# Attention weights read from a PSUM bank of their own, and weighing in pieces of two chunks

**Trace summary.** One profiled execution on the slowest core, in us unless ns is written; L12 is line 12 of the kernel. 1 busy time (PEld: TensorE's weight loads), 2 busy tenths in 40 slices (PEclk: granted clock), 3 DMA queues, 4 the chain that ended last, 5 costly groups with the idle time before them and its releaser, 6 DMA issues. The chain is left out here.

```text
span 7099.8 us, 82385 instructions
## 1 busy us (share of the span) xinstructions
PE 4541.7 (64%) x22100; PEld 3450.5 (49%) x22100; DVE 3866.9 (54%) x9224; ACT 3572.3 (50%) x9073; POOL 3997.8 (56%) x3964
## 2 busy tenths in 40 slices
PE   5444355445576367656777895777895777895443
PEld 3444233323454245454555784555794555673332
DVE  7222232245676367666777445777545777663233
ACT  3334133234454345365666565665575666555554
POOL 0666566647773677536666226766225666215665
PEclk6555566667777677787788997888897888997666
DMA  1111233333442444346667226667326666423333
GB/s 58 54 50 50 61 96 94 90 94 107 117 112 63 115 112 118 76 146 196 197 196 191 75 84 197 196 197 193 86 80 190 196 196 195 113 88 116 92 92 90
DMA packets 395658, 864.23 MB, mean 122 GB/s; under 512 B 93353, under 2 KB 203851, under 8 KB 391763
## 3 DMA queue, kind: packets, MB, share of 16 engines
q0 software_dynamic: 209680, 608.73, 31.8%
q1 hardware_dynamic: 177296, 246.02, 10.5%
q10 hardware_dynamic: 8243, 4.30, 0.2%
HBM read 743.33 MB, written 115.44 MB: 121 GB/s over the span
## 5 line engine op out<-in xcount | busy, mean ns | idle before, releaser
L757 POOL DMA_INDIRECT ring<-tab_kv,idx_i x1044 | 1095.1, 1049 | 540.2 <-issue 289.7
L757 POOL DMA_INDIRECT ring<-tab_z,src_i x880 | 973.0, 1106 | 338.8 <-issue 264.2
L1014 DVE TENSOR_TENSOR acc<-acc,pp 128x264 f32 x1576 | 666.6, 423 | 752.9 <-PE pp L828 136.6
L1189 PE MATMUL pp<-ring,oh 128*128 128x256 f32 x1760 | 610.7, 502 | 626.1 <-issue 319.3
L828 PE MATMUL pp<-ring,scratch 128*128 128x264 f32 x1760 | 668.0, 519 | 382.9 <-DVE acc L1014 141.5
L1323 DVE TENSOR_TENSOR acc<-acc,pp 128x256 f32 x880 | 370.2, 421 | 883.4 <-remote 258.1
L1189 PEld LDWEIGHTS pp<-ring,oh 128*128 128x128 f32 x1760 | 414.8, 251 | 822.6 <-issue 664.4
L828 PE MATMUL pp<-ring,X 128*128 128x264 f32 x2088 | 706.0, 471 | 132.2 <-DVE acc L1014 93.0
L785 PE MATMUL pq<-Qs,oht 128*128 x4176 | 618.5, 307 | 119.1 <-DVE X L927 50.4
L856 ACT ACTIVATE oht<-oht,part_c 128x1024 bf16<-128x1024 bf16 x284 | 323.5, 1139 | 665.2 <-DMA oht<-lo_row_s 376.8
L828 PEld LDWEIGHTS pp<-ring,scratch 128*128 128x128 f32 x1760 | 389.7, 247 | 549.7 <-issue 311.7
(11 more groups left out here) (363 smaller groups left out, 9385.6 us busy)
## 6 DMA issues: line engine op xcount, KB each, us to landing
oht<-lo_row_p SPq DMA_DIRECT2D x174, 256.0 KB
oht<-lo_row_s SPq DMA_DIRECT2D x110, 256.0 KB
drow<-in_dst SPq DMA_DIRECT2D x25, 1024.0 KB
tab_h<-hs SPq DMA_DIRECT2D x25, 1024.0 KB, 4.4
tab_kv<-X SPq DMA_DIRECT2D x50, 396.0 KB, 2.7
tab_kv<-X SPq DMA_DIRECT2D x50, 384.0 KB, 3.4
ring<-tab_kv,idx_i POOLq DMA_INDIRECT x1044
ring<-tab_z,src_i POOLq DMA_INDIRECT x880
```

What stands on the lines that cost most here:

```text
L757: nc.gpsimd.indirect_dma_start(out=one(w, c, 0, row), out_offset=None, in_=table, in_offset=bass.IndirectOffsetOnAxis(ap=idx[:, w * WC + c ...
L1014: nc.vector.tensor_tensor(a, a, pp[(w * NU + p) % NB][:, 0:W8], ALU.add).then_inc(s_acc, 1)
L1189: last = nc.tensor.matmul(bank[:, c * D:(c + 1) * D], oh[:, b, 2 * k + c, :], ring[:, b, k, c, :], start=True, stop=True)
```

**Timings so far.**

| what | value |
|---|---|
| time, median of 3 | 7101.94 us (7093.28 to 7115.99) |
| profiled execution: its time, its span | 7101.93 us, 7099.8 us |
| busy PE, DVE, ACT, POOL | 4541.7, 3866.9, 3572.3, 3997.8 us |
| gathers of the four-head layers, `ring<-tab_z` | 880, mean 1106 ns, median 947 ns, first starts at 1547.5 us, last at 2959.8 us |
| gathers of the eight-head layers, `tab_kv` | 1392 from 3192.8 to 6063.9 us |
| 150 us windows of a four-head layer (2400 to 2850 us) | 100 to 101 gathers |
| 150 us windows of an eight-head layer (3300 to 3900 us) | 98 or 99 gathers |
| L1006, weighing, 128x1024 | 481 times, mean 1217 ns |
| L1006, weighing, 128x512 | 87 times, mean 684 ns |
| DVE busy in 100 us of 3400 to 3900 us | 75.4 to 78.2 us |

**Task.**

```python
# four heads, two layers
e = jax.nn.leaky_relu(el[src] + er[dst], negative_slope=NEG_SLOPE)
e_max = jax.ops.segment_max(e, dst, num_segments=n)
ex = jnp.exp(e - e_max[dst])
denom = jax.ops.segment_sum(ex, dst, num_segments=n)
alpha = ex / denom[dst]
msg = z[src] * alpha[:, :, None]
out = jax.ops.segment_sum(msg, dst, num_segments=n)
...
# eight heads, three layers
scores = jnp.sum(q_dst * kt, axis=-1) / scale
...
e = jnp.exp(scores - m[dst])
w = e / (s[dst] + 1e-10)
agg = jax.ops.segment_sum(V[src] * w[..., None], dst, num_segments=N)
```

**Modification.** In the four-head layers `ex_t` moves to a PSUM bank of its own, `px`, and the aggregation has five banks in place of six. Weighing reads the exponentials from that bank and no longer from ScalarE's copy in the ring (the copy stays, since the aggregation sums it), and W3 stands ahead of D3, so that the bank is read before it is written anew. In the eight-head layers each of W0, W1 and W2 becomes two pieces of two chunks, V and W, of which only W signals TensorE, and V0 alone stands ahead of P6: the second piece of the first quad and S0 now follow P6.

```diff
-    ORDER_V_DOTS = order("W0 S0 P6 R0 W1 P7 S1 t D1 A0 R1 D2 A1 W2 D3 A2 S2 W3 R2 A3 S3 A4 R3 A5")
-    ORDER_V_SUMS = order("W0 P12 P13 W1 P14 P15 W2 t D1 A0 A1 D2 A2 A3 D3 W3 A4 A5 B A6 A7 A8 A9 A10 A11 L")
+    ORDER_V_DOTS = order("V0 P6 W0 S0 R0 V1 P7 W1 S1 t D1 A0 R1 V2 D2 A1 W2 D3 A2 S2 W3 R2 A3 S3 A4 R3 A5")
+    ORDER_V_SUMS = order("W0 P12 P13 W1 P14 P15 W2 t D1 A0 A1 D2 A2 W3 A3 D3 A4 A5 B A6 A7 A8 A9 A10 A11 L")
...
-        NU, NB = WC // UC, 3 if dots else 6
+        NU, NB = WC // UC, 3 if dots else 5
...
-            sc_t, diff, ex_t = pc[:, 0:P], pc[:, P:2 * P], pc[:, 2 * P:3 * P]
+            px = pc if dots else s.ps("px", [P, 512])
+            sc_t, diff, ex_t = pc[:, 0:P], pc[:, P:2 * P], px[:, 2 * P:3 * P]
...
-                    def weigh(w, q):
-                        if q == 0:
+                    def weigh(w, c0, c1):
+                        if c0 == 0:
                             e.wait_ge(s_ex, w + 1)
-                        c1 = 4 * q + (2 if dots and q == NQ - 1 else 4)
-                        v = span(w, 4 * q, c1, 0, D).rearrange("p c (h x) -> p c h x", h=heads)
-                        ex = span(w, 4 * q, c1, D, D + heads)
-                        nc.vector.tensor_tensor(v, v, bc(ex, 3, D // heads), ALU.mult).then_inc(s_m, 1)
+                        v = span(w, c0, c1, 0, D).rearrange("p c (h x) -> p c h x", h=heads)
+                        ex = span(w, c0, c1, D, D + heads) if dots else ex_t.rearrange("p (h c) -> p c h", h=HD)[:, c0:c1, 0:heads]
+                        return nc.vector.tensor_tensor(v, v, bc(ex, 3, D // heads), ALU.mult)
...
+                            elif kind == "V" and b >= 0:
+                                weigh(b, 4 * p, 4 * p + 2)
                             elif kind == "W" and b >= 0 and p < quads(b):
-                                weigh(b, p)
+                                if not dots:
+                                    weigh(b, 4 * p, 4 * p + 4).then_inc(s_m, 1)
+                                elif p == NQ - 1:
+                                    weigh(b, 4 * p, 4 * p + 2).then_inc(s_m, 1)
+                                else:
+                                    weigh(b, 4 * p + 2, 4 * p + 4).then_inc(s_m, 1)
```

**Predicted.** The prediction took GpSimd's gathers to bound the four-head layers and a loop through ScalarE's own share and VectorE's P6 the eight-head layers: 7102 - 100 + 150 = 7152 us, with 7010 to 7240 us in 8 of 10 cases.

**After the run.** Slower: a run takes 1.0% more time than it did.

The changed kernel takes 7180.4 us (median of 7 runs, 7161.43 to 7192.91) against 7106.58 us for the kernel before (8 runs, 7093.28 to 7116.39): ratio 1.0103, 95% interval 1.0088 to 1.0118, so about 73 us slower. The time lies in the range by luck: the sum behind it had -100 us for the four-head layers, which cost 41, and +150 us for the eight-head layers, which cost about 32, and the two errors cancelled.

A forecast was written before the change was run, and what follows sets the result against it.

The forecast's parts named there:

- Gathers freed: Four-head layers: weighings reading both operands from SBUF delay gathers; reading from PSUM should end delays worth 140 us.
- GpSimd stays the limit: Four-head layers: an undelayed GpSimd round of 20.0 us still exceeds the compute engines' 17.8 us; gain taken as 100 us.
- the missing sixth bank: Four-head layers: one fewer aggregation bank takes some of the gain; no separate size given, included in the -100 us.
- the waits for row broadcasts: Four-head layers: these waits take some of the gain; no separate size given, included in the -100 us.
- Eight-head layers, +150 us: Eight-head layers: +2.0 us a round, +174 us over 87 rounds, taken as +150 us because other waits absorb part.
- The moved work: Eight-head layers: half of W0 (0.6 us) and S0 (1.2 us) now fall behind P6's wait, lengthening the loop each round.
- The small term: Eight-head layers: splitting W1 and W2 into pieces adds 0.15 us each per round.
- The rival: P6's wait off the loop: eight-head cost only 30 us, four-head gain 130 us, 7002 us; over 0.3% faster, chance 0.27.

**Why the time was right and the sum behind it wrong.**

The main cause of the 73 us is that the four-head layers lost their short rounds: the compute engines (VectorE, TensorE and ScalarE) needed about 24 us a round (the distance of two rescales of `acc`) instead of often under 19, and GpSimd, whose gathers had become faster, had to wait for them. With the four-head part alone the kernel took 1.0058 times as long, 41 us. The rest, some 32 us by 1.0103 / 1.0058 (16 to 48 by the intervals), belongs to the eight-head layers; the added instructions of the multiplies in two pieces, run by themselves, measured 17 us of it (1 to 33). The time was predicted well by luck, since the errors of the two parts cancelled.

**Gathers freed: the mechanism was right.** The prediction read from one long gather (1.94 us beside 0.95) that a weighing with both operands in SBUF holds up a gather that starts inside it, and that an operand from PSUM would not. The mean gather fell from 1106 to 960 ns, 128 us in all against 140 predicted. Before, 173 of the 880 gathers took over 1.1 us, and 170 of these start inside a weighing; with the exponentials in PSUM 170 gathers start inside a weighing, and none of them took over 0.96 us. For the harmlessness of an add that reads PSUM the prediction showed a gather that had begun 0.43 us before the add, which proves nothing; but 151 gathers before start inside such an add, and none took over 0.96 us. The Trainium skill, SBUF — State Buffer, "SBUF: two separate sides", says that a VectorE instruction with two SBUF inputs and a GpSimd operation that reads SBUF exclude each other for the whole instruction, and that the one that starts first holds up the other. By that rule the long multiplies delay the gathers and the PSUM read ends it, and both traces agree. The other way round they don't: 57 multiplies before start inside a running gather and took 1.21 to 1.23 us like the rest, and there the measurement decides.

**"GpSimd stays the limit", -100 us: this step failed.** The prediction compared an undelayed round of GpSimd, 20.0 us, with 17.8 us for the compute engines, and took the second as theirs in the changed kernel too. The layers became 41 us slower. GpSimd's waits for a free ring slot grew from 25.5 to 99.9 us in a stretch of 500 us. The 17.8 us was no misreading of the kernel before: there 23 of 48 rounds with gathers took under 19 us (the mean of 23.0 and 22.6 us a round in the two layers comes from rounds of 23 us and from five of over 30). But with the change none of the 48 took less than 21.3 us, and the layers ran at 639.1 / 27 = 23.7 and 634.0 / 27 = 23.5 us a round. A pace read from the kernel before was carried over to a kernel whose order and operands the change had altered.

**What made the rounds longer.** Each of two edits does it by itself. Moving the fourth weighing step ahead of the last maximum scan, with nothing else changed, measured 1.0071, and no round under 19.6 us; the prediction had left this cost out. At five banks the same move is the difference between 0.9989 and 1.0104. There the next round's first weighing waited for ScalarE's copy of the exponentials (109.4 us in 22 waits, 600 us of a layer). The read from PSUM gave back 33 us of it. But with the weighing step put back and TensorE waiting for it, the PSUM read still measured 1.0079, with no round under 21.1 us. The prediction had named the missing sixth bank as a cost: five banks alone measured 0.9989, so at the old order it is none. Its other cost, the waits for row broadcasts, was small at most: five slots for the broadcast rows, which took away ScalarE's wait for them altogether, left 1.0045 of 1.0058.

What stays open is the mechanism that sets these rounds at about 24 us. The kernels with the PSUM read and three slots for the broadcast rows share a slower aggregation product on TensorE: the median of a record, 1650 to 2200 us, is 490 ns before and 647 in the change, in these lines:

```profile
L828 PE MATMUL pp<-ring,scratch x743: 386/490/809, 1651.4 to 2199.8; 128*128 128x264 f32 x186
```
```profile
L829 PE MATMUL pp<-ring,scratch x722: 386/647/810, 1649.8 to 2200.0; 128*128 128x264 f32 x181
```

The granted clock of six windows of 150 us in these layers is 0.70 to 0.77 of full speed before and 0.68 to 0.71 after. But with five slots the median was 498 ns and the ratio still 1.0045, and with the early weighing step and the SBUF read it was 490 ns at 1.0071 and 1.0104. So a slower product isn't the cause of the long rounds in all of these kernels, and isn't shown to be it in any.

**Eight-head layers, +150 us: right in sign, nearly five times too large.** Two terms were summed (they come to 2.1 us a round, not 2.0), and the large one was wrong. The moved work (half of the first weighing step, W0, and the first scoring step, S0, 1.8 us a round) was put on the loop in full. With the move and one quad in pieces the kernel measured 0.9995, so it costs nothing measurable. The prediction read the chain wrongly: it took the wait ahead of P6, an add to `acc`, for a wait on ScalarE's own share of the weighing in that round. P6 adds a unit of the window before, and needs the own share of the round before. The trace had shown it. The two own shares before the wait of 3.54 us that the prediction built on:

```profile
3579.52 3.49 ACT L877 ACTIVATE H<-H 128x32 f32<-128x32 f32 x16
...
3599.68 3.49 ACT L877 ACTIVATE H<-H 128x32 f32<-128x32 f32 x16
...
3604.73 0.43 DVE L1014 TENSOR_TENSOR acc<-acc,pp 128x264 f32 x1 [3.54 <-remote]
```

The one that P6 needs is the first; it ended at 3583.0 us, 18 us before the wait began, and what ended the wait the profile doesn't name. In another round P6 starts without a wait, ahead of the own share of its round:

```profile
4659.89 0.42 DVE L1014 TENSOR_TENSOR acc<-acc,pp 128x264 f32 x1
...
4660.09 3.48 ACT L877 ACTIVATE H<-H 128x32 f32<-128x32 f32 x16
```

VectorE's waits have several places in a round, and they trade: with the work moved, P6 to the next rescale took 6.00 us in place of 4.08, but the sum of the waits ahead of three adds (the third and the fifth of a round, and P6) rose only from 5.31 to 5.71 us. A round after the change, with P6 at 3659.83:

```profile
3655.53 0.43 DVE L1014 TENSOR_TENSOR acc<-acc,pp 128x264 f32 x1 [2.72 <-PE pp L829]
...
3657.34 0.68 DVE L1006 TENSOR_TENSOR ring<-ring 128x512 f32<-128x512 f32 x1
3659.83 0.43 DVE L1014 TENSOR_TENSOR acc<-acc,pp 128x264 f32 x1 [1.80 <-PE pp L829]
3660.17 0.68 DVE L1006 TENSOR_TENSOR ring<-ring 128x512 f32<-128x512 f32 x1
3660.78 1.21 DVE L928 TENSOR_TENSOR X<-ring,pq 128x1024 f32<-128x1024 f32 x1
```

The small term was the pieces, and it was sized by the wrong measure. The durations (0.68 us twice against 1.22) differ by 0.15 us, but back to back the next instruction starts before the last one's time is over: 0.60 us after the start of a piece (0.61 from 3660.17 to 3660.78 above), 1.135 us after that of a whole multiply. So a split adds 0.07 us, three splits 0.21 us a round, 18 us over 87 rounds; VectorE's busy time rose by 22.6 us. With the pieces and nothing else moved behind P6 the kernel took 1.0024 times as long, 17 us (1 to 33 by the interval), and the three layers took 34.5 us longer between rescales in the one profiled execution. That is about half of what the eight-head part cost by the ratios, or more by the span; the intervals are too wide to say what the other half is.

**The rival.** The strongest way to a faster kernel asked for two things at once. One of them came (moved work is taken up by VectorE's idle time, the eight-head layers cost about 32 us); the other, the four-head gain of 130 us in full, did not.

**What to carry to other kernels.**

A busy engine with almost no waits is the limit of the kernel before; what the other engines would need without it has to be known for the changed kernel, not for the old one. Look at the length of every round and not at the mean: a mean of 23 us was made of rounds of 17 and of 60. In a fixed order of steps, count the waits of all places in a round: work moved behind one wait is often paid by another that shrinks, while added instructions are not. Price an added instruction by the distance between starts, not by durations that overlap. A safety condition that forces a step to another place (here the fourth weighing ahead of the scan) has a price that belongs in the sum.

**What was new about the hardware.**

- In these traces a gather of GpSimd is held back when it starts inside a two-operand SBUF multiply, until about its end: 1.94 us where the multiply had started 0.09 us earlier. Some shorter instructions with all operands in SBUF hold it for less: an add of 256 columns (0.42 us) for up to 1.20 us in all, and in the changed kernel a scan of 128 columns (0.48 us), with a median of 1127 ns over 35 gathers. With one operand in PSUM the multiply takes the same time (1213 ns median against 1217) and the longest of the 880 gathers fell from 2.016 us to 1.207. A multiply that starts inside a gather isn't lengthened (57 of them, 1210 to 1226 ns).
- Splitting the multiplies of the eight-head layers shortened the longest gather there from 1965 to 1436 ns, and the mean of those into `ring` from 1049 to 998 ns (those into `H` rose from 1035 to 1075), without a gain in time.
- A gap of some 8 us between TensorE's last recorded product and ScalarE's copy that needs it came up at 22 of 24 copies in 600 us of one layer (five banks) and at 22 of 25 (six banks) when the fourth weighing stood ahead of the scan and read SBUF, and at 2 of 26 before, with no cause that the profile shows.
